# Scaling of the attention output on GpSimd, transposes at the stage boundary moved, up projected ahead of gate

## What was changed

It does four things. `unit_scale` multiplies on GpSimd instead of VectorE, is handed to it together with the reciprocal, and a new `unit_ready` lets the early tiles begin after 20 steps instead of 18 (13 as before after the last bank of a pass). When attention is over, early tiles' transposes not yet issued are no longer awaited there: they follow among the late tiles, two tiles behind. The last unit's reciprocal and scaling are queued ahead of the first late tile instead of ahead of later ones. In the gate-and-up stage up is projected ahead of gate, and the last late tile takes the early tiles' way through the LayerNorm: two ScalarE instructions and the normalisation on VectorE.

```diff
         s_dve = Sem(st, nc, "s_dve")
         s_act = Sem(st, nc, "s_act")
+        s_pool = Sem(st, nc, "s_pool")
         s_ini = Sem(st, nc, "s_ini")
         s_xb = [Sem(st, nc, f"s_xb{i}") for i in range(NTS)]
...
         pv_at = {}
         evac_at = [0]
-        wo_ready = {}
+        wo_ready, scaled = {}, {}
         def scores(j):
...
             o = ostg[u % NOS]
             wait(dve, s_pe, pv_at[j])
-            wait(dve, s_dve, ostg_free[u % NOS])
+            wait(dve, s_pool, ostg_free[u % NOS])
             evac_at[0] = s_dve.inc(dve.tensor_copy(o[:, :], ops[:, :]))
             i = u % 4
...
             wait(sp_q, s_lw[i], s_lw[i].n)
             k = 0
-            wait(sp_q, s_dve, lb_free[k])
+            wait(sp_q, s_pool, lb_free[k])
             s_lb[k].inc(sp_q.dma_start(
                 lb[k][:, :], linvd[u:u + 1, :].partition_broadcast(64)), 16)
...
             p, g = u // NBANK, u % NBANK
             o = ostg[u % NOS]
-            wait(dve, s_lb[k], s_lb[k].n)
+            wait(pool, s_lb[k], s_lb[k].n)
             for h in range(2):
-                s_dve.inc(dve.tensor_mul(
+                s_pool.inc(pool.tensor_mul(
                     ofm[64 * h:64 * h + 64, p * TOWN + g * 512:p * TOWN + g * 512 + 512],
                     o[0:64, h * 512:(h + 1) * 512], lb[k][:, h * 512:(h + 1) * 512]))
-            ostg_free[u % NOS] = s_dve.n
-            lb_free[k] = s_dve.n
-            wo_ready[u] = s_dve.n
+            ostg_free[u % NOS] = s_pool.n
+            lb_free[k] = s_pool.n
+            scaled[u] = s_pool.n
+        def unit_ready(u):
+            wo_ready[u] = scaled[u]
...
         ybf_at, x1T_at, ln_ready = {}, {}, {}
         early_next = [0]
+        turned = [0]
         over = [False]
...
             waits = []
             if t % 4 == 0 and h == 0:
-                waits = [(s_dve, max(wo_ready[p * NBANK + g] for p in range(NPASS))),
+                waits = [(s_pool, max(wo_ready[p * NBANK + g] for p in range(NPASS))),
                          (s_wo, s_wo.n)]
             mms = [(slice(0, 512), ofm[:, kc * TOWN + t * 128:kc * TOWN + t * 128 + 128],
...
                 yield from early_half(t, 0)
                 yield from early_half(t, 1)
-                if t > 1:
-                    yield from turned_early(t - 2)
+                while turned[0] <= t - 2 and not over[0]:
+                    if turned[0] in ybf_at:
+                        turned[0] += 1
+                        yield from early_turn(turned[0] - 1)
+                    else:
+                        yield WAITS
             yield from turn_on(None)
-            if early_next[0] > 1:
-                yield from turned_early(early_next[0] - 2)
-        def turned_early(t):
-            while t not in ybf_at:
-                yield WAITS
-            yield from early_turn(t)
         def settle(now):
...
-                late = (6, 13) if done["g"] == NBANK - 1 else (8, 18)
+                late = (6, 13) if done["g"] == NBANK - 1 else (8, 20)
                 pending.append((tick[0] + late[0], lambda u=u: unit_recip(u)))
-                pending.append((tick[0] + late[1], lambda u=u: unit_scale(u)))
+                pending.append((tick[0] + late[0], lambda u=u: unit_scale(u)))
+                pending.append((tick[0] + late[1], lambda u=u: unit_ready(u)))
                 pending.sort(key=lambda e: e[0])
             if done["p"] < NPASS - 1 and j % 13 == 12:
...
             begun, fresh = fresh, now
         over[0] = True
-        for got in work:
-            if got == WAITS:
-                settle(NJ + 5)
+        for _ in work:
+            pass
         settle(NJ + 5)
         att_pe = s_pe.n
...
             g, i = t // 4, t % 2
             if t % 4 == 0:
-                wait(pe, s_dve, max(wo_ready[p * NBANK + g] for p in range(NPASS)))
+                wait(pe, s_pool, max(wo_ready[p * NBANK + g] for p in range(NPASS)))
                 if t == 0:
                     wait(pe, s_wo, s_wo.n)
...
-        first_late = early_next[0]
-        turned = max(first_late - 1, 0)
-        for t in range(first_late, NTT):
-            if t == first_late + 1:
-                settle(NJ + 6)
-            if t == NTT - 4:
-                settle(NJ + 100)
+        settle(NJ + 100)
+        for t in range(early_next[0], NTT):
             out_proj(t)
-            while turned <= t - 2:
-                turn(turned)
-                turned += 1
-            normalised(t)
+            while turned[0] <= t - 2:
+                turn(turned[0])
+                turned[0] += 1
+            if t < NTT - 1:
+                normalised(t)
+            else:
+                rstd_early(t)
+                ybf_early(t)
         wo_done = s_pe.n
         wait(pool, s_pe, wo_done)
...
                 j = hc % 2
                 wait(pe, s_wg[i], wgu_at[n])
-                wait(pe, s_act, gps_free[0])
                 if n == 0:
                     wait(pe, s_dve, max(pp_free))
-                for c in range(NCH):
-                    mm = pe.matmul(gps[:, :], wgu[i][:, c * 128:(c + 1) * 128],
-                                   xt[:, c * 512:(c + 1) * 512],
-                                   start=(c == 0), stop=(c == NCH - 1))
-                g_done = s_pe.inc(mm)
                 wait(pe, s_dve, ups_free[j])
                 for c in range(NCH):
...
                                    xt[:, c * 512:(c + 1) * 512],
                                    start=(c == 0), stop=(c == NCH - 1))
-                wgu_free[i] = s_pe.inc(mm)
+                s_pe.inc(mm)
+                wait(pe, s_act, gps_free[0])
+                for c in range(NCH):
+                    mm = pe.matmul(gps[:, :], wgu[i][:, c * 128:(c + 1) * 128],
+                                   xt[:, c * 512:(c + 1) * 512],
+                                   start=(c == 0), stop=(c == NCH - 1))
+                g_done = wgu_free[i] = s_pe.inc(mm)
                 wait(act, s_pe, g_done)
                 wait(act, s_dve, sgb_free[j])
...
             preload_table_set(nc, "silu_and_others")
             gate_up(g)
-            while turned < NTT:
-                turn(turned)
-                turned += 1
+            while turned[0] < NTT:
+                turn(turned[0])
+                turned[0] += 1
             down(g)
         wait(sp_q, s_out, s_out.n)
```

## What the kernel has to compute

```python
Q, K, V = (proj(Wq), proj(Wk), proj(Wv))
O = flash_attention(Q, K, V, causal, scale=1/8)   # acc / l, per head and row
x = layernorm(x + O @ Wo.T)
h = silu(x @ wg.T) * (x @ wu.T)                   # int weights times 1/127
x = layernorm(x + h @ wd.T)
```

## Where the time went without the edit

| | |
|---|---|
| time, median of 3 (lowest to highest) | 1341.56 us (1340.66 to 1342.15) |
| profiled execution: its own time / its span | 1345.58 us / 1344.5 us |
| spans of the eight cores in it | 1333.4 to 1344.5 us |
| TensorE busy | 1258.3 us, 94% of the span |
| ScalarE busy | 713.3 us, 53% |
| VectorE busy | 474.7 us, 35% |
| GpSimd busy | 99.9 us, 7% |
| granted TensorE clock, mean of the slowest core | 0.986 |

### Profiler output for the unedited kernel

How to read it: one execution, slowest core, us unless ns; L and a number is a source line. 1 busy time by engine, 2 the same in 40 slices (tenths; PEclk the granted TensorE clock), 3 DMA queues, 4 the chain that set the end, 5 groups by cost and what they waited for, 6 DMA issues and landing times.

```text
span 1344.5 us, 26677 instructions; the slowest of 8 cores (1333.4 to 1344.5 us)
## 1 busy us (share of the span) xinstructions
PE 1258.3 (94%) x9968; PEld 684.6 (51%) x9968; DVE 474.7 (35%) x871; ACT 713.3 (53%) x792; POOL 99.9 (7%) x194
## 2 busy tenths in 40 slices
PE   4989999999999999999887988999999999999997
PEld 2645656656556566565443543444444444444443
DVE  1444344343443444434232666112222222132223
ACT  0058878888788788888797836112011311311123
POOL 2000000000000000000110000210011001101100
PEclk9999999999999999999997989999999999999999
DMA  9914323434243342334991010762055324513412
GB/s 154 166 23 52 54 49 57 57 57 57 41 64 53 53 64 41 49 43 64 183 179 39 10 71 10 263 214 79 29 146 155 110 72 150 168 50 117 152 62 109
DMA packets 39448, 119.85 MB, mean 89 GB/s; under 512 B 13344, under 2 KB 13344, under 8 KB 37152
## 3 DMA queue, kind: packets, MB, share of 16 engines
q0 software_dynamic: 24672, 100.68, 35.2%
q1 hardware_dynamic: 14656, 17.47, 4.4%
HBM read 145.13 MB, written 27.39 MB: 128 GB/s over the span
## 4 chain that ended last, share of the span: by engine, by line
PE 83%; DMA 6%; ACT 4%; DVE 3%; issue 3%; POOL 0%; DVEq 0%; ACTq 0%; SPq 0%; POOLq 0%
PE pp L352 18%; PE ops L675 15%; PE dps L1120 12%; PE gps L1060 12%; PE ups L1066 12%; PE sps L625 8%; ACT pt L633 3%; DMA xb<-xP 3%; PE dps L964 3%; DMA lb<-linvd 2%; DMA linvd<-rcol 1%; DVE kbuf L368 1%; PE pp L311 1%; PE pp L272 1%; DVE ofm L716 0%
## 5 line engine op out<-in xcount | busy, mean ns | idle before, releaser
L633 ACT ACTIVATE pt<-sps,cbias 128x1024 bf16<-128x1024 f32 x544 | 578.7, 1115 | 113.5 <-PE sps L625 105.8
L675 PE MATMUL ops<-pt,vbuf 64*65 64x512 bf16 (+3 forms) x2560 | 337.7, 347 | 12.6 <-DVE rcol L700 6.9
L1072 ACT ACTIVATE sgb<-gps 128x512 bf16<-128x512 f32 x96 | 57.3, 597 | 369.0 <-PE gps L1060 369.0
L625 PE MATMUL sps<-qbuf,kbuf 64*128 64x512 bf16 (+3 forms) x1280 | 224.0, 349 | 12.2 <-ACT pt L633 11.4
L352 PE MATMUL pp<-xb,wkq 64*128 64x512 bf16 x1344 | 191.0, 378 | 19.1 <-DVE kbuf L368 14.3
L675 PEld LDWEIGHTS ops<-pt,vbuf 64*65 64x65 bf16 x2560 | 157.1, 108 | 98.3 <-issue 33.2
L1060 PE MATMUL gps<-x1T,wgu 128*128 128x512 bf16 x768 | 182.9, 381 | 2.8 <-ACT sgb L1072 2.8
L1066 PE MATMUL ups<-x1T,wgu 128*128 128x512 bf16 x768 | 181.7, 379 | 0.0
L1120 PE MATMUL dps<-wd,hbuf 128*128 128x512 bf16 x768 | 166.4, 379 | 0.0
L1075 DVE SCALAR_TENSOR_TENSOR hbuf<-ups,sgb 128x512 bf16<-128x512 f32 x96 | 66.4, 692 | 264.6 <-PE ups L1066 260.2
L1060 PEld LDWEIGHTS gps<-x1T,wgu 128*128 128x128 bf16 x768 | 75.3, 98 | 94.1 <-issue 4.6
(11 more groups left out here) (71 smaller groups left out, 624.1 us busy)
## 6 DMA issues: line engine op xcount, KB each, us to landing
wgu<-wgub POOLq DMA_DIRECT2D x96, 512.0 KB, 3.9
wgub<-wguP POOLq DMA_DIRECT2D x24, 512.0 KB, 7.1
xb<-xP POOLq DMA_DIRECT2D x8, 1024.0 KB, 36.8
lb<-linvd SPq DMA_DIRECT2D x32, 256.0 KB, 3.8
x<-xtok POOLq DMA_DIRECT2D x16, 512.0 KB, 10.6
yout<-x SPq DMA_DIRECT2D x15, 512.0 KB, 2.6
wdb<-wdP POOLq DMA_DIRECT2D x12, 512.0 KB, 7.3
wd<-wdb POOLq DMA_DIRECT2D x6, 1024.0 KB, 7.1
```

The costliest lines, as they stand in the source:

```text
L625: mm = pe.matmul(buf[:, h * 512 + so:h * 512 + so + w], kt[r, kb * 128:kb * 128 + 128], qt[r, g * 512 + q0:g * 512 + q0 + w], start=True, ...
L633: exp_at[j] = s_act.inc(act.activation(pt[j % NPT][:, :], buf[:, :], AF.Exp, bias=cbias[p % 2][:, 0:1]))
L675: mm = pe.matmul(ops[:, h * 512 + q0:h * 512 + q0 + w], vt[r, c0:c0 + 65], pt[j % NPT][r, h * 512 + so:h * 512 + so + w], start=(s["first" ...
L1072: gps_free[0] = s_act.inc(act.activation(sgb[j][:, :], gps[:, :], AF.Silu, scale=QS))
```

## On the chip

About level: a run takes 0.4% less time than it did.

| | before | after |
|---|---|---|
| median | 1342.0 us | 1337.3 us |
| ratio, 95% interval | | 0.996, 0.9949 to 0.997 |
| span of the profiled execution | 1344.5 us | 1335.6 us |
| spans of the cores in it, mean | 1333.4 to 1344.5, 1339.7 us | 1329.1 to 1335.6, 1332.6 us |

The kernel became faster by 0.4%, 4.7 us, where 21.8 us were forecast.

The account below looks back on a forecast made before the run. TensorE, busy for 94% of the span, was taken to set the end; ended waits and slow matmuls summed to 6.7 + 5.9 + 5.0 + 4.2 = 21.8 us from 1341.6, giving 1320 us, between 1310 and 1332 us.

Parts of the forecast that it names:

- The last pass: Last pass of attention: the scaling waits alone on GpSimd for the spread reciprocals, so TensorE's 6.74 us wait falls by 6.7 us.
- The entry to the late tiles: End of attention: transposes left to the late tiles have their input in time; 3.5 us wait and 2.4 us slow matmuls go.
- The last bank: Last bank, after attention: division queued about four tiles sooner; TensorE's 3.3 us wait for its scaling and 1.7 us slow matmuls go.
- Up ahead of gate: Gate-and-up stage: up stands before the second gate; its 2.8 us wait for the first silu and 1.4 us slowness go.
- The multiplies: Scaling multiplies moved off VectorE, which is 35% busy: nothing counted for them; if GpSimd's run long, the kernel could end slower.

## Afterwards

### Why the prediction was wrong

The direction was right and the size was not: 4.7 us came where 21.8 us were forecast, and 1337.3 us lies above the range of 1310 to 1332 us. The main cause is that the largest expected gain, TensorE's wait in the last pass, stayed: it was 3.0 to 6.7 us by core before and 3.0 to 8.3 us after. It hangs on the division's short DMAs, which took long beside the bulk loads of the residual: with the change kept and only the residual loads of tiles 8 to 15 moved out of that stretch the wait vanished on all cores and the kernel took 1330.4 us, 8.5 us less by the ratios to the kernel before.

- **The last pass, 6.7 us forecast, nothing gained.** The step that failed said that on GpSimd the scaling waits alone, and nothing behind it. It does not: the sums of a unit go to one of two staging buffers, which is free only when the unit two back has been scaled. Before, VectorE stood 6.97 us in front of the scaling; after, it stood 11.78 us in front of the copy into that buffer, and TensorE behind it. What both wait for is the division's round trip by DMA: the reciprocals are written to HBM and spread from there. With the change the 4 KB write of the reciprocals took 6.3 to 8.8 us by core; without the residual loads beside it, 1.75 to 3.3 us. The reverse was seen too: with eight of those loads issued in one burst beside the division, in the kernel before, the write and the spreading together took 15.8 to 19.2 us instead of 9.9 to 13.4 us, and TensorE's wait rose to between 8.9 and 12.3 us. With the loads put off and each held until TensorE had done the matmuls issued up to then, again in the kernel before, with the scaling still on VectorE and the order of its work unchanged, the wait was 0.2 us. So the loads beside the division were the cause, with the scaling on either engine. The Trainium skill's page "DMA: Bandwidth & Descriptors", section "Queues, rings and completion order", says that each DMA engine takes turns between its queues packet by packet; the lengthening of SyncE's small DMAs beside GpSimd's loads fits that, though no run tells turn-taking at the DMA engines from a load on HBM.
- **The entry to the late tiles, 5.9 us forecast, little gained.** The forecast said that transposes left to the late tiles have their input in time, so that their wait of 3.5 us and 2.4 us of slow matmuls go. The first half was right. That nothing else waits there was taken for granted: the first late matmul waits for a count of ScalarE, taken after the last early tile's LayerNorm, though the banks it guards were read out earlier. It stood 3.0 to 3.4 us by core, and the 16 matmuls that it opened took 5.63 instead of 3.62 us on the slowest core. With the count taken sooner that wait was gone, and the stretch from the last early to the last late matmul fell from 46.0 to 42.2 us.
- **The last bank, 5.0 us forecast.** TensorE's wait of 3.3 us for the last unit's scaling went, as forecast. The 1.7 us for slow matmuls behind it were a mis-sized term: they were read off the slowest core. In the kernel before itself three of the eight cores (5 to 7) had the same wait and ran the matmuls behind it in 3.61 us; the granted clock of that stretch was 0.67 of full speed on the slowest core and 1.00 on core 5. With the scaling put back on VectorE the same wait of 3.32 us was followed by 16 matmuls of 3.61 us on its slowest core too. Why the clock fell on some cores and not on others no run shows. And 1.25 us came back as a new wait, since the transposes of two tiles follow each other among the late tiles and share one PSUM buffer. Entry and last bank together gained 3.0 us (49.0 to 46.0), not 10.9.
- **Up ahead of gate, 4.2 us forecast.** The second gate was to lose its wait of 2.8 us for the first silu and the slow matmuls behind it. About 4.4 us came: it started without a wait and took 1.89 us instead of 3.31 us. From the last late matmul to the end it was 512.1 us, mean of the cores, in each run with gate first and 507.6 to 508.2 us in each with up first; the other way through the last tile's LayerNorm lies in the same stretch and was not run by itself.
- **The multiplies, counted as nothing since VectorE is 35% busy.** GpSimd's took 1301 ns each against VectorE's 684 ns, and VectorE's mask multiplies grew from 366 to 449 ns on average. The last early matmul of the attention did not start sooner (778.9 against 778.6 us, mean of the cores). With the scaling back on VectorE and the rest of the change kept the time was 1336.7 us, ratio 0.9948 (0.9933 to 0.9964), no slower than the whole change, so that taking them off VectorE gained nothing that can be measured.

The mean span of the cores fell by 7.1 us between the two profiled executions, the median time by 4.7 us. Part of the difference is that the profiled execution before, 1345.6 us, lay above its median; and the time is that of the slowest core, while the wait in the last pass differs from core to core and from execution to execution. With the loads moved the spans of an execution lie 2.1 to 6.1 us apart, without it 5.9 to 8.9 us. With the loads moved and the guard, that count of ScalarE, taken sooner the kernel took 1326.1 us, so that some 11 of the 17 us missing from the forecast lay in these two waits. The rest was not followed up; the transposes' new wait of 1.25 us and the mis-sized slow matmuls are part of it.

### What to carry to other kernels

Before a wait is booked as a gain by moving it to another engine, follow what it waits for and the buffers that it holds: with two staging buffers the producer waits as long as before. Where a short DMA lies in the chain, look at what bulk loads are in flight beside it, and time those by the order of the work, since an engine without compute in its queue runs ahead and issues them in a burst, as GpSimd did with eight of them in 4.2 us. A guard taken as "everything issued so far" grows with every instruction that is put ahead of it.

### What the runs showed of the hardware

VectorE's bf16 multiplies of two SBUF tensors became slower while GpSimd multiplied. In the kernel after, with the loads put off:

```profile
703.88 2.74 POOL L718 TENSOR_TENSOR ofm<-ostg,lb 64x512 bf16<-64x512 f32 x2 [8.42 <-DMA lb<-linvd]
```

```profile
704.66 0.83 DVE L654 TENSOR_TENSOR pt<-pt,mk 128x512 bf16<-128x512 bf16 x1 [0.58 <-ACT pt L634]
...
705.66 1.23 DVE L654 TENSOR_TENSOR pt<-pt,mk 128x512 bf16<-128x512 bf16 x1 [0.18 <-ACT pt L634]
```

Beside GpSimd's two multiplies the masks took 0.83 and 1.23 us; the one of the same shape that started just before them took 0.42 us, and in the kernel before none took more than 0.43 us. In the whole kernel VectorE's busy time fell by only 24.0 us (474.7 to 450.7), though 64 multiplies of 0.684 us, 43.8 us, had left it; the masks (67.5 against 54.9 us) and the squares of K and Q, bf16 multiplies in SBUF like them (36.5 against 31.0 us), make up 18.1 of the missing 19.8 us. The Trainium skill's page "SBUF — State Buffer", section "Who interferes with whom", states that a VectorE instruction with two SBUF inputs contends with a GpSimd instruction that reads SBUF; these rows agree. Its page "GPSIMD Engine Reference", section "3.1 Elementwise — side-by-side cycle accounting", has GpSimd 1.96 times slower than VectorE at a float32 tensor_tensor addition of 2048 elements; for the multiplies here, 512 elements from float32 to bf16, it is 1301 / 684 = 1.9.
